# Second sort beside the pairs of the first stage, dense rows inside the first sort

### Which function is being tuned?

```python
# first layer: h = x W^T + b, each node adds h of its sources' other ends
msgs = h[dst]
x = layernorm(x + segment_sum(msgs, src, num_segments=N))

# second layer: three rounds of message passing, four weight matrices
def spmm(z):
    out = zeros_like(z).at[dst].add(z[src])
    return out.at[src].add(z[dst])
zs = [x, spmm(x), spmm(spmm(x)), spmm(spmm(spmm(x)))]
x = layernorm(x + einsum("knf,kfo->no", stack(zs), weights))
```

### What was edited?

Dense groups are placed between the events of the first sort: one at each turn, and one whenever the sort has gone on by SPACE and the next turn is far enough off; groups that find no place follow the facts. On each engine a group is cut into a "tick", which works on neighbouring groups at once (VectorE does the sums' statistics of group m-1 and the rows' statistics of group m+1, TensorE turns m+1 and multiplies m, ScalarE applies m-2). The statistics of the rows get four buffers in place of two. The second sort becomes a generator, and each pair of the first stage lets it go on by one step: at most two single steps to a pair, or one step with payload to two pairs, and one turn to a pair. It uses bank 5, which the transposes of x1 had as their second bank; these now have bank 4 alone. The list DEST is turned after the second sort. The first stage is written out for all blocks on PE, ACT and DVE, where a loop ran before; SyncE keeps its loop.

```diff
+        def woven(until, space):
+            events = list(network())
+            m, credit, late = 0, 0.0, None
+            for at, (kind, arg, two) in enumerate(events):
+                yield kind, arg, two
+                credit += took(kind, two)
+                room = 0.0
+                for k, _, t in events[at + 1:]:
+                    if k == "turn":
+                        break
+                    room += took(k, t)
+                if late is not None and kind != "flip":
+                    yield "copies", late, False
+                    late = None
+                if late is None and m < until and (kind == "turn" or credit >= space and room > 5.0):
+                    yield "rows", m, False
+                    late, credit, m = m, credit - space, m + 1
+            if late is not None:
+                yield "copies", late, False
...
+        def by_pair():
+            n, half, last = 2, 0, 2
+            for kind, arg, two in network(LOGN):
+                if kind == "turn":
+                    n, half = last + 2, 0
+                    for w in range(1 + two):
+                        yield n, kind, w, two
+                        n += 1
+                else:
+                    yield n, kind, arg, two
+                    last = n
+                    if kind == "step":
+                        half += 1 + two
+                        if half >= 2:
+                            n, half = n + 1 + two, 0
...
+        SPACE = 3.65
+        NA_1 = sum(kind == "rows" for kind, _, _ in woven(NA, SPACE))
...
-            gp.wait_ge(starts_done, 1)
+            gp.wait_ge(starts_done, 2)
...
+            def dense_tick(m):
+                if m + 1 < NA:
+                    dense_turn(m + 1, False)
+                dense_mul(m)
+            dense_turn(0, True)
+            pe.wait_ge(w_ready, 1)
+            nv, buf, other = PACK_V, sort_a, sort_b
+            for kind, arg, two in woven(NA, SPACE):
+                if kind == "rows":
+                    dense_tick(arg)
+                if kind in ("rows", "copies"):
+                    continue
...
+            pe.wait_ge(dxt_copied, 2 * min(NA_1, NA - 1) + 2)
+            for n, t in enumerate((sort_out[:, 0, :], flag_x, sort_spare[:, 1, :], partner_x)):
+                for a in range(A):
+                    mm = pe.transpose(bank[n][:, a * P:(a + 1) * P], t[:, a * P:(a + 1) * P], ident[:, :])
+            mm.then_inc(facts_turned, 1)
+            pe.wait_ge(index_done, 1)
+            for m in range(NA_1, NA):
+                dense_tick(m)
...
+            def second_sort():
+                nv, ncopy, buf, other, at = 1, 0, pair_in, sort_out if pair_in is sort_spare else sort_spare, 0
+                for n, kind, arg, two in by_pair():
+                    while at < n:
+                        yield
+                        at += 1
+                    if kind == "turn":
+                        pe.wait_ge(pair_v, nv + two)
+                        pe.wait_ge(pair_copied, ncopy)
+                        for a in range(A):
+                            mm = pe.transpose(bank[5][:, a * P:(a + 1) * P], buf[:, arg, a * P:(a + 1) * P], ident[:, :])
+                        mm.then_inc(pair_turned, 1)
+                        ncopy += 1
+                    ncopy += kind == "step" and two
+                    nv += did_v(kind, two)
+                    if kind == "step" or kind == "turn" and arg == two:
+                        buf, other = other, buf
...
-            pe.wait_ge(w_ready, 1)
-            dense(0, NA)
+            pe.wait_ge(dapplied, 2 * NA)
+            sorting = second_sort()
             def gather_sums(i, q):
...
-                b = 4 + q % 2
+                b = 4
                 pe.wait_ge(x1_done, HP * i + q + 1)
-                if not (isinstance(i, int) and i == 0 and q < 2):
-                    pe.wait_ge(x1t_copied, HP * i + q - 1)
+                if HP * i + q > 0:
...
                     if within(q, 4, head, tail):
                         last_power(*lagged(i, q, 4))
+                    next(sorting)
...
-            with pe.Fori(2, NB) as i:
+            for i in range(2, NB):
...
+            def dense_tick(kind, m):
+                if kind == "rows":
+                    if m >= 2:
+                        dense_apply(m - 2)
+                else:
+                    if m + 1 < NA:
+                        dense_copy(m + 1)
+                    if m >= 1:
+                        dense_root(m - 1)
+            dense_copy(0)
             nv, nturn, ncopy, buf, other = PACK_V, 0, 0, sort_a, sort_b
-            for kind, _, two in network():
+            for kind, arg, two in woven(NA, SPACE):
+                if kind in ("rows", "copies"):
+                    dense_tick(kind, arg)
+                    continue
...
+                    if kind == "turn":
+                        nturn += 1
+                        act.wait_ge(pair_turned, nturn)
+                        act.copy(other[:, arg, :], bank[5][:, :]).then_inc(pair_copied, 1)
+                        ncopy += 1
...
-                copy_pair(x1t, q, 4 + q % 2, x1t_copied)
+                copy_pair(x1t, q, 4, x1t_copied)
...
+            def dense_tick(m):
+                if m >= 2:
+                    dense_scale(m - 2)
+                if m >= 1:
+                    dense_z(m - 1)
+                if m + 1 < NA:
+                    dense_x(m + 1)
+                if m >= 1:
+                    dense_var(m - 1)
+            dense_x(0)
             ncopy, nstep, buf, other = 0, 0, sort_a, sort_b
             keys_at = sv.n
-            for kind, arg, two in network():
+            for kind, arg, two in woven(NA, SPACE):
+                if kind == "rows":
+                    dense_tick(arg)
+                if kind in ("rows", "copies"):
+                    continue
...
+            def second_sort():
+                ncopy, nstep, buf, other, at = 0, 0, pair_in, sort_out if pair_in is sort_spare else sort_spare, 0
+                keys_at, merging = kv.n, False
+                for n, kind, arg, two in by_pair():
+                    while at < n:
+                        yield
+                        at += 1
+                    if two and not merging:
...
                     if q == 2 and following is not None:
                         equal(i + 1, following, True, (0,))
+                    next(sorting)
                     if within(q, 1, head, tail):
                         add_messages(*lagged(i, q, 1))
             equal(0, 0, True)
+            sorting = second_sort()
             first_stage(0, following=1, head=True)
-            first_stage(1, following=2)
-            with ve.Fori(2, NB - 1) as i:
+            for i in range(1, NB - 1):
```

More of the change, by code:

```diff
@@ L161, in gnn_kernel @@
         dy = sb("dy", [P, 2, 4, D])
-        dstat_x = sb("dstat_x", [P, 2, 4, 3])
+        dstat_x = sb("dstat_x", [P, DX, 4, 3])
         dstat_z = sb("dstat_z", [P, 2, 4, 3])
@@ L299, in did_v, with took @@
         def did_v(kind, two):
-            return {"step": 5 if two else 2, "flip": 1, "turn": 0}[kind]
+            return {"step": 5 if two else 2, "flip": 1, "turn": 0}.get(kind, 0)
+        def took(kind, two):
+            return {"step": 2.6 if two else 1.0, "flip": 0.4, "turn": 0.0}[kind]
+        def woven(until, space):
[32 more added lines that the diff above has]
+                            n, half = n + 1 + two, 0
         moves = sum(kind != "flip" for kind, _, _ in network())
@@ L306, in gnn_kernel @@
         PACK_V = 9
+        SPACE = 3.65
+        NA_1 = sum(kind == "rows" for kind, _, _ in woven(NA, SPACE))
+        assert max(n for n, _, _, _ in by_pair()) + 8 < HP * NB
         SORT_V = PACK_V + sum(did_v(kind, two) for kind, _, two in network())
@@ L343, in _, with dense_rows_for @@
             sp.dma_start(bias_bc[:, :], b0.partition_broadcast(P)).then_inc(weights_in, 16)
+            def dense_rows_for(m):
+                if m + DX < NA:
+                    load_dense(sp, m + DX)
+                if m >= 2:
+                    store_dense(sp, m - 2)
+            for m in range(DX):
+                load_dense(sp, m)
             sp.wait_ge(guard_set, 1)
@@ L347, in _ @@
             sp.dma_start(keys_dram[P + NSORT:].rearrange("(a f) -> a f", a=1), kbefore[0:1, 0:P]).then_inc(keys_out, 16)
+            for m in range(NA_1):
+                dense_rows_for(m)
             sp.wait_ge(keys_done, 1)
@@ L360, in _ @@
             sp.dma_start(seg_dram.rearrange("(p f) -> p f", f=FREE), seg8[:, :]).then_inc(seg_out, 16)
[L362 to L367, removed]
+            for m in range(NA_1, NA):
+                dense_rows_for(m)
+            store_dense(sp, NA - 2)
+            store_dense(sp, NA - 1)
             def segments(gb, i):
@@ L590, in _ @@
             pe.wait_ge(signs_copied, 2)
-            nv, buf, other = PACK_V, sort_a, sort_b
-            for kind, _, two in network():
[L593 to L632, removed]
```

(251 more changed lines are left out.)

### Where does the old version spend its time?

The page is one execution under the profiler, slowest core; times in us unless marked ns, Lnnn a source line. Parts: engine busy times, 40 slices in busy tenths (PEclk is TensorE's granted clock), DMA queues, the critical chain, the costliest instruction groups (busy, mean ns, idle before and its releaser), DMA issues. The chain is left out here.

```text
span 4304.6 us, 69590 instructions
## 1 busy us (share of the span) xinstructions
PE 3498.2 (81%) x17711; PEld 3039.0 (71%) x17711; DVE 2235.1 (52%) x5155; ACT 1481.9 (34%) x3543; POOL 2336.9 (54%) x2386
## 2 busy tenths in 40 slices
PE   0110199998999999998899998999989999788980
PEld 0100088887888888887788887888868888677870
DVE  9788766666667676765111111111146767455650
ACT  2330156664444444433122221222213333355550
POOL 0002000004777777774677766777757777566556
PEclk5555599999999999999999999999989999899995
DMA  0002056665777777675799997999969999799994
GB/s 17 0 0 50 0 196 231 229 228 187 210 213 211 208 212 209 207 208 173 242 315 315 317 304 227 315 317 314 317 209 317 319 317 315 279 346 351 356 345 158
DMA packets 513867, 999.18 MB, mean 232 GB/s; under 512 B 75078, under 2 KB 256418, under 8 KB 507470
## 3 DMA queue, kind: packets, MB, share of 16 engines
q1 hardware_dynamic: 372238, 598.95, 40.8%
q0 software_dynamic: 113856, 298.15, 24.0%
q10 hardware_dynamic: 27648, 100.68, 6.2%
HBM read 595.99 MB, written 413.78 MB: 235 GB/s over the span
## 5 line engine op out<-in xcount | busy, mean ns | idle before, releaser
L512 POOL DMA_INDIRECT got<-r_dram,index x1176 | 1155.0, 982 | 370.5 <-issue 272.5
L731 PE MATMUL bank<-wk,own 128*128 128x256 f32 x4704 | 1213.4, 380 | 5.8 <-DVE seam_res L1450 3.4
L731 PEld LDWEIGHTS bank<-wk,own 128*128 128x128 f32 x4704 | 895.6, 191 | 133.9 <-issue 10.5
L898 ACT COPY res<-bank 128x512 f32<-128x512 f32 x784 | 460.0, 587 | 1394.8 <-PE bank L734 1147.8
L512 POOL DMA_INDIRECT got<-in_x_dram,index x392 | 380.6, 971 | 734.9 <-PE bank L676 651.9
L734 PE MATMUL bank<-got,eq 128*128 128x256 f32 x2352 | 704.5, 381 | 26.0 <-DMA got<-r_dram,index 25.7
L654 PE MATMUL bank<-wk,dxt 128*128 128x256 f32 x3136 | 716.7, 382 | 0.0
L1352 DVE TENSOR_TENSOR eq<-seg_bc,segcol 128x512 f32<-128x512 uint8 x294 | 203.1, 691 | 963.3 <-DMA seg_bc<-seg_dram 507.2
L654 PEld LDWEIGHTS bank<-wk,dxt 128*128 128x128 f32 x3136 | 586.4, 192 | 73.3
L734 PEld LDWEIGHTS bank<-got,eq 128*128 128x128 f32 x2352 | 445.9, 191 | 94.5 <-DMA got<-r_dram,index 25.5
L512 POOL DMA_INDIRECT own<-in_x_dram,index x392 | 390.6, 996 | 121.6 <-issue 119.2
(11 more groups left out here) (250 smaller groups left out, 3337.2 us busy)
## 6 DMA issues: line engine op xcount, KB each, us to landing
r_dram<-res SPq DMA_DIRECT2D x588, 256.0 KB, 4.5
own<-x1t_dram SPq DMA_DIRECT2D x588, 256.0 KB
dx<-in_x_dram SPq DMA_DIRECT2D x100, 512.0 KB, 4.2
out_dram<-dy SPq DMA_DIRECT2D x100, 512.0 KB, 2.9
x1t_dram<-x1t SPq DMA_DIRECT2D x196, 256.0 KB, 3.2
y_dram<-x SPq DMA_DIRECT2D x196, 256.0 KB
dx<-in_x_dram ACTq DMA_DIRECT2D x96, 512.0 KB, 7.7
out_dram<-dy ACTq DMA_DIRECT2D x96, 512.0 KB, 6.5
```

The costliest lines, as they stand in the source:

```text
L512: gp.indirect_dma_start(dst, None, table, bass.IndirectOffsetOnAxis(index[:, field, t:t + 1], 0)).then_inc(s, 16)
L731: pe.matmul(o, own[:, j, c * P:(c + 1) * P], wk[:, 3 - s, c, :], start=(c == 0), stop=False)
L898: act.copy(dst[:, 2 * q:2 * q + 2, :].rearrange("p g d -> p (g d)"), bank[b][:, :]).then_inc(w, 1)
```

### How fast was the old version?

| | before |
|---|---|
| median of 3 runs | 4300.73 us (4296.44 to 4308.12) |
| profiled execution, its own time | 4306.58 us |
| its span | 4304.6 us |
| PE busy in the span | 3498.2 us (81%) |
| DVE busy | 2235.1 us (52%) |
| ACT busy | 1481.9 us (34%) |
| POOL busy | 2336.9 us (54%) |
| mean granted clock of PE | 0.912 |

### What was predicted before the run?

The prediction took VectorE to bound the woven first sort. The first stage starting about 300 us earlier, less 80 us for its lengthening, gave 220 us off: 4080 us, between 4025 and 4160.

### What happened to the run time?

The kernel now needs 7.9% less time.

| | before | after |
|---|---|---|
| median | 4299.42 us (4296.44 to 4308.12) | 3963.11 us (3961.39 to 3965.67) |
| span of the profiled execution | 4304.6 us | 3959.6 us |
| first sort ends (with its rows, after) | 323 us | 572 us |
| first matmul of the first stage | 1012.1 us | 639.2 us |
| length of the first stage (first to last gather matmul) | 994.5 us | 1029.0 us |

The kernel takes 0.9215 of the time before (95% interval 0.9199 to 0.9231), 336 us less. In the profiled executions the first stage starts 373 us earlier, takes 34.5 us longer, and what follows it takes 6.6 us less: 345 us, the difference of the spans.

The account below looks back on a forecast made before the run.

Parts of the forecast that it names:

- VectorE would set the pace of the woven sort: First sort with dense rows woven in: VectorE, not TensorE, limits it, 320 us for a hundred groups.
- The price of a woven group: VectorE's work per dense group in the first sort: about 3.2 us, 320 us for all, ending near 640 us.
- the sort's idle time is filled: First sort: about 260 us is VectorE's busy work; its idle time around the turns is filled by woven rows.
- the forecast start of the stage: First stage: it should start about 300 us earlier, after the woven rows and with the second sort moved beside it.
- the second sort would leave the path ahead of the stage: Second sort, about 165 us long before, no longer runs in front of the first stage.
- VectorE's wait for the square root would not be filled: First stage: this wait, 119.5 us in 820, follows VectorE's own statistics, so sort steps placed earlier don't fill it.
- the 75 us that the stage was to lose: First stage: lengthened 75 us by sort work on VectorE, plus about 5 us for added transposes.
- half of the sort would lengthen the stage: First stage: of some 150 us of second-sort work on VectorE, half was let lengthen the stage.
- The slower outcome that had been priced: Woven sort: TensorE's clock stays 0.50, about 9 us a group, over 900 us; kernel near 4380 us; slower: 0.04.

### Why was the prediction right in direction and too small?

The main cause of the measured 336 us: two stretches in which one engine worked and the other stood idle were laid over stretches where that other engine had room. Undoing one at a time shows it. With both undone the kernel took 4276.4 us; with only the dense rows woven into the first sort 4100.7, 176 us less; with only the second sort beside the pairs 4133.4, 143 us less; with both 3963.1. The rest against the 4303 us that the kernel before took beside these runs, 27 us, comes from a part that the description of the change doesn't name and the prediction gave no term: SyncE now issues the load of a later group ahead of a store, where the store came first. With both moves undone TensorE's stretch for the hundred serial groups was 434 us, against 460 in the kernel before; with the store put first again as well it was 464 us and the kernel took 4305.9. Once the rows are woven, VectorE sets their pace; whether the order of loads still matters there wasn't tried.

The forecast was 4080 us with a lower bound of 4025; 3963.1 us lies below it. Both moves and their direction were right; two terms of the sum were mis-sized, both to the same side. Point by point:

- That VectorE would set the pace of the woven sort was right: it was busy 511.9 of 550 us.
- **The price of a woven group was the first step that failed.** About 3.2 us of VectorE was assumed, 320 us for a hundred, put on top of the sort's end at 320 us: an end near 640 us. Measured, the sort with 98 groups in it ended at 572 us, 249 us after the sort alone, 2.5 us a group. Two things were wrong in the term. A tick, VectorE's work for one group between two steps of the sort, holds it for 2.57 us, since its instructions overlap at their ends; the sum of their lengths overstates it. And the forecast said that the sort's idle time is filled, but 640 leaves it in: its own 260 us of sort and 320 us of groups, from 20 us on, end at 600. Busy time, which counts overlap once, rose by 255 us (256.9 for the sort alone, 511.9 with the rows), and the idle time fell only from 46 to 38 us: VectorE's waits around the sort's transposes went from 45 us to 5, but 31 us of small new waits, for sums, roots and payload copies, took most of their place. The term was too high by 71 us, and the forecast start of the stage, 300 us earlier, became 373. What else was off in that start nearly cancels: the hundred groups had taken 460 us and not 450, the second sort with its list 174 and not 165, and two groups found no place in the first sort and came after it, 22 us.
- That the second sort would leave the path ahead of the stage was right: run ahead of the woven kernel's stage it put that stage's start back by 170 us, for 165 forecast.
- **That VectorE's wait for the square root would not be filled was the second step that failed**, and with it the 75 us that the stage was to lose, 80 with the 5 us for added transposes. The stage went from 994.5 to 1029.0 us, 34.5 us, the added transposes included. Before, ScalarE came to the root late, behind copies that waited for TensorE, so about half of the wait was not the root's own time; with VectorE later, ScalarE stood ready, and the wait fell from 0.79 us to 0.41 us. Over the whole stage it went from 152.7 to 111.7 us, and the wait for gathered rows from 99.7 to 54.5. The rest was firm: with four steps of the sort to a pair the wait for the root was still 0.40 us and the stage took 1049.9 us, while two steps nearly fit. That half of the sort would lengthen the stage wasn't worked out from a row; with the sort run ahead of it the stage took 991.3 us, so the sort, 135 us of VectorE's time by itself, lengthened it by 38.
- The slower outcome that had been priced, 4380 us with TensorE left at a granted clock of 0.50 by gaps between groups, didn't come: the woven sort had 0.95 with TensorE busy 471 of 550 us.

That the stages behind the first took 6.6 us less in the profiled execution was not traced to a cause; it is one execution of each.

### What carries over to other kernels?

Look for stretches in which the one engine that is busy is the one that idles elsewhere, and price the overlay by the busy time of a stretch, not by the sum of instruction lengths. A wait that ends on another engine is only as firm as that engine's own waits: look whether it came late because of something else, and if so count that part as room: here the wait for the root gave up about half and kept 0.4 us. And look at every queue's order when a change moves work: on a queue that issues both loads and stores, put the load first where the store's condition comes later, which was worth 29 us in the serial rows.

### What did the runs show of the hardware?

On VectorE two independent 128x256 f32 operations start 0.33 to 0.34 us apart, though each is 0.42 us long; where the second reads what the one before wrote and waits for its semaphore, as between two steps of the sort, it is 0.46 us (696.97 to 697.43 us). TensorE kept a clock of 0.95 through a stretch of 550 us in which 86% of its time was busy, near its level of 2.4 GHz, where the sort without the rows had 0.50, the level of 1.2 GHz (27.5 us busy of 303).
